# Attention scores of a small language tower: one head per bank in 32-row tiles, in place of one sequence per bank over block-diagonal copies

**Profile.** One profiled execution on the slowest core, in us unless ns is written; L12 is line 12 of the kernel. 1 busy time (PEld: TensorE's weight loads), 2 busy tenths in 40 slices (PEclk: granted clock), 3 DMA queues, 4 the chain that ended last, 5 costly groups with the idle time before them and its releaser, 6 DMA issues.

```text
span 578.5 us, 14228 instructions
## 1 busy us (share of the span) xinstructions
PE 491.0 (85%) x4100; PEld 378.9 (65%) x4100; DVE 443.3 (77%) x1757; ACT 411.5 (71%) x694; POOL 378.1 (65%) x571
## 2 busy tenths in 40 slices
PE   0778689998989999999999899999899899988644
PEld 0445467776767777776677777777677677765543
DVE  5256577886887888888778788877878788887887
ACT  1326577877878887887778788887788688866730
POOL 6566465776667767777666666766766767542575
PEclk9989889998999999999989999999999899989855
DMA  4145444544454545455444545444444445433344
GB/s 99 22 81 118 101 105 91 103 109 100 105 113 103 104 104 107 104 106 112 89 92 105 106 110 113 95 104 97 110 93 92 100 107 112 105 92 93 74 103 115
DMA packets 89634, 57.74 MB, mean 100 GB/s; under 512 B 27408, under 2 KB 79248, under 8 KB 89488
## 3 DMA queue, kind: packets, MB, share of 16 engines
q1 hardware_dynamic: 83472, 47.55, 33.2%
q0 software_dynamic: 6144, 9.97, 12.5%
HBM read 11.08 MB, written 4.19 MB: 26 GB/s over the span
## 4 chain that ended last, share of the span: by engine, by line
PE 38%; ACT 17%; issue 16%; DVE 11%; POOL 8%; another core or an unknown queue 4%; SPq 2%; DMA 1%; ACTq 1%; DVEq 0%; POOLq 0%
PE psum L924 5%; PE psum L861 4%; PE psum L945 4%; PE psum L917 4%; ACT L520 3%; PE psum L968 3%; POOL G L344 3%; POOL rs L355 3%; PE psum L943 3%; ACT L527 3%; PE psum L897 2%; PE psum L931 2%; ACT q_mask L498 2%; ACT o_t L459 2%
## 5 line engine op out<-in xcount | busy, mean ns | idle before, releaser
L344 POOL DMA_INDIRECT G<-table,idx x128 | 126.6, 989 | 61.2 <-issue 58.9
L355 POOL TENSOR_TENSOR rs<-rs,minus_half 128x4 f32<-128x4 f32 x96 | 100.9, 1051 | 16.7 <-POOL rs L352 10.0
L669 DVE TENSOR_REDUCE neg_max<-psum 128x4 f32<-128x512 f32 x128 | 83.4, 673 | 1.4 <-PE psum L917 1.4
L837 PE MATMUL psum<-wt,hid 128*128 128x64 f32 x512 | 66.6, 286 | 9.0 <-ACT hid L520 8.6
L761 DVE SCALAR_TENSOR_TENSOR R<-t,rs,u 128x64 f32 (+1 forms) x128 | 52.3, 467 | 24.5 <-POOL rs L412 24.5
L837 PEld LDWEIGHTS psum<-wt,hid 128*128 128x128 f32 x512 | 62.9, 200 | 12.2 <-ACT hid L520 12.1
L527 ACT ACTIVATE prob<-psum 128x512 f32<-128x512 f32 x128 | 69.8, 613 | 0.9 <-PE psum L880 0.6
L352 POOL TENSOR_SCALAR rs<-mv 128x4 f32<-128x4 f32 x96 | 22.8, 237 | 70.5 <-DVE mv L580 67.1
L585 DVE TENSOR_SCALAR x<-R,mv,rs 128x64 f32 (+1 forms) x256 | 62.4, 308 | 4.9 <-POOL rs L355 4.9
L520 ACT ACTIVATE hid<-psum,wt 128x512 f32<-128x512 f32 x64 | 40.5, 684 | 28.6 <-remote 20.0
L878 PE MATMUL psum<-max_row,ones_r 128*128 128x512 f32 x128 | 54.4, 425 | 0.6 <-issue 0.4
(11 more groups left out here) (116 smaller groups left out, 1148.9 us busy)
## 6 DMA issues: line engine op xcount, KB each, us to landing
q_bd<-q_s SPq DMA_DIRECT2D x256, 64.0 KB
k_bd<-k_hi SPq DMA_DIRECT2D x128, 64.0 KB
k_pair<-k_hi SPq DMA_DIRECT2D x64, 128.0 KB
k_pair<-k_lo SPq DMA_DIRECT2D x64, 128.0 KB
out<-R SPq DMA_DIRECT2D x11, 256.0 KB, 3.1
G<-table,idx POOLq DMA_INDIRECT x128
wt<-packed SPq DMA_DIRECT2D x1, 1028.5 KB, 5.1
out<-R SPq DMA_DIRECT2D x2, 512.0 KB, 3.9
```

The lines of the kernel that those rows point to most:

```text
L344: pool.indirect_dma_start(G[par][:, b, :], None, table, bass.IndirectOffsetOnAxis(ap=idx[par][:, b:b + 1], axis=0),).then_inc(gathered[par ...
L355: pool.tensor_tensor(rs[:, :], rs[:, :], minus_half[:, :], ALU.pow).then_inc(S[dst], 1)
L669: dve.tensor_reduce(neg_max[:, HEADS * s:HEADS * s + HEADS], bank[SCORES[s]][:, :].rearrange("p (h k) -> p h k", h=HEADS), AX, ALU.max, ne ...
L837: last = mm(bank[ffn_bank(d) + 1][:, s * D:(s + 1) * D], hid[:, m, slot(s)[0]], w["w_2"][:, m * D:(m + 1) * D], start=(m == 0), stop=(m == 1))
```

**Starting point.**

| What | Before |
|---|---|
| Time, median of 3 (us) | 588.7 (579.99 to 597.07) |
| The profiled execution's time (us) | 580.27 |
| Its span (us) | 578.5 |
| TensorE busy (us, share of the span) | 491.0 (85%) |
| VectorE busy | 443.3 (77%) |
| ScalarE busy | 411.5 (71%) |
| GpSimd busy | 378.1 (65%) |
| Mean granted TensorE clock (share of full speed) | 0.947 |
| DMA queue of the loads, copies and stores: moved, share of 16 engines | 47.55 MB, 33.2% |

**Reference program.**

```python
q = heads((x @ Wq.T + bq).astype(jnp.float32))
k = heads((x @ Wk.T + bk).astype(jnp.float32))
v = heads((x @ Wv.T + bv).astype(jnp.float32))
attn = jnp.einsum('bhnd,bhmd->bhnm', q, k) * SCALE
attn = jax.nn.softmax(attn, axis=-1)
out = jnp.einsum('bhnm,bhmd->bhnd', attn, v)
```

**Patch.** A PSUM score bank now holds one head of all four sequences. Each product runs on the 32 rows of its head, as a tile at rows 0, 32, 64 or 96 of the array, and reads `q_s`, `k_hi` and `k_lo` as the projections left them; `q_s` has two buffers. The three copies, their DMAs, their zeroing and their semaphores are gone. A step has 16 products of 128 columns for the first scores where it had 4 of 512, and for the second it has 4 of 512 columns (maxima) and 32 of 128 where it had 4 of 512 and 8 of 256. The first scores now wait for all four exponentials of the group before, and the transposed scores start after the next group's `q_s` and `k_lo` are done.

```diff
-        q_s = sb("q_s", [P, GT], F32R)
-        q_bd = [sb(f"q_bd{p}", [P, GB, 2, 2, P], F32R) for p in range(2)]
-        k_pair = [sb(f"k_pair{p}", [P, 2, GT], F32R) for p in range(2)]
-        k_bd = sb("k_bd", [P, GB, HEADS, P], F32R)
+        q_s = [sb(f"q_s{p}", [P, GT], F32R) for p in range(2)]
...
-                    wait(sp, "st_ready", GB, c - 1)
-                    sp.dma_start(max_row[0:1, :, :].rearrange("p b (h q) -> p (b h) q", h=HEADS
-                                                              ).bitcast(F32),
+                    wait(sp, "st_ready", HEADS, c - 1)
+                    sp.dma_start(max_row[0:P:ROW, :].rearrange("h (b q) -> h b q", b=GB
+                                                               ).bitcast(F32),
                                  max_t[:, :].bitcast(F32)).then_inc(S["max_row_in"], 16)
-                if on(b):
-
-                    wait(sp, "kh_ready", 1, b)
-                    wait(sp, "s_ready", GB, b - 1)
-                    for h in range(HEADS):
-                        rows = slice(32 * h, 32 * h + 32)
-                        sp.dma_start(k_bd[rows, :, h, :].bitcast(F32),
-                                     k_hi[1 - odd][rows, :].rearrange("p (b k) -> p b k", b=GB
-                                                                      ).bitcast(F32)
-                                     ).then_inc(S["k_bd_in"], 16)
-
-                    wait(sp, "st_ready", GB, b - 2)
-                    for pair in range(2):
-                        rows = slice(64 * pair, 64 * pair + 64)
-                        sp.dma_start(k_pair[1 - odd][0:64, pair, :].bitcast(F32),
-                                     k_hi[1 - odd][rows, :].bitcast(F32)
-                                     ).then_inc(k_pair_in[1 - odd], 16)
-
-                    wait(sp, "qs_ready", 1, b)
-                    for h in range(HEADS):
-                        rows = slice(32 * h, 32 * h + 32)
-                        for part in range(2):
-                            to = slice(64 * part + 32 * (h % 2), 64 * part + 32 * (h % 2) + 32)
-                            sp.dma_start(q_bd[1 - odd][to, :, h // 2, h % 2, :].bitcast(F32),
-                                         q_s[rows, :].rearrange("p (b q) -> p b q", b=GB
-                                                                ).bitcast(F32)
-                                         ).then_inc(q_bd_in[1 - odd], 16)
-                    wait(sp, "kl_ready", 1, b)
-                    for pair in range(2):
-                        rows = slice(64 * pair, 64 * pair + 64)
-                        sp.dma_start(k_pair[1 - odd][64:P, pair, :].bitcast(F32),
-                                     k_lo[1 - odd][rows, :].bitcast(F32)
-                                     ).then_inc(k_pair_in[1 - odd], 16)
...
-                    if on(b - 2):
-                        act.wait_ge(k_pair_in[1 - odd], (half + odd) * 64)
-                    ends(act, "k_bd_in", 64, b - 2)
+                    ends(act, "st_ready", HEADS, b - 2)
...
-                for s in range(GB):
+                for h in range(HEADS):
                     if on(c):
                         ends(act, "pv_ready", 1, c - 1)
-                        wait(act, "st_ready", GB, c, s + 1)
-                        act.activation(prob[:, s, :, :].rearrange("p h q -> p (h q)"),
-                                       bank[SCORES[s]][:, :], ACT.Exp, scale=SCALE
-                                       ).then_inc(S["prob_ready"], 1)
-                    if s == 0 and on(e) and not late(i):
+                        wait(act, "st_ready", HEADS, c, h + 1)
+                        act.activation(prob[:, :, h, :],
+                                       bank[h].rearrange("p (b q) -> p b q", b=GB),
+                                       ACT.Exp, scale=SCALE).then_inc(S["prob_ready"], 1)
+                    if h == 0 and on(e) and not late(i):
...
-            for tile in q_bd:
-                dve.memset(tile[:, :, :, :, :].bitcast(F32), 0.0)
-            dve.memset(k_bd[:, :, :, :].bitcast(F32), 0.0).then_inc(bd_zeros_ready, 1)
...
-            def maxima(c, seqs):
-
-                for s in seqs:
-                    wait(dve, "s_ready", GB, c, s + 1)
-                    dve.tensor_reduce(neg_max[:, HEADS * s:HEADS * s + HEADS],
-                                      bank[SCORES[s]][:, :].rearrange("p (h k) -> p h k", h=HEADS),
+            def maxima(c, heads):
+
+                for h in heads:
+                    wait(dve, "s_ready", HEADS, c, h + 1)
+                    dve.tensor_reduce(neg_max[:, GB * h:GB * h + GB],
+                                      bank[h].rearrange("p (b k) -> p b k", b=GB),
                                       AX, ALU.max, negate=True).then_inc(S["max_ready"], 1)
...
-                    if on(c):
-                        dve.wait_ge(q_bd_in[odd], half * 128 + 128)
-                    ends(dve, "s_ready", GB, b - 1)
-                    dve.scalar_tensor_tensor(by_row(q_s[:, :]), two_banks(Q_BANKS), w["b_q"],
+                    ends(dve, "st_ready", HEADS, b - 2)
+                    dve.scalar_tensor_tensor(by_row(q_s[1 - odd][:, :]), two_banks(Q_BANKS), w["b_q"],
...
-                                  V[1 - odd][:, s, h, :], prob[:, s, h, :],
+                                  V[1 - odd][:, s, h, :], prob[:, slot(s)[1], h, :],
...
-            def scores_t(c, odd, seqs):
-
-                for s in seqs:
-                    tok, at = slot(s)
-                    mm(bank[SCORES[s]][:, :], ones_r[:, :], max_row[:, s, :], start=True, stop=False)
-                    for pair in range(2):
-                        last = mm(bank[SCORES[s]][:, pair * 2 * P:(pair + 1) * 2 * P],
-                                  k_pair[odd][:, pair, tok],
-                                  q_bd[odd][:, at, pair, :, :].rearrange("p h q -> p (h q)"),
-                                  start=False, stop=(pair == 1))
-                    last.then_inc(S["st_ready"], 1)
+            def shifts():
+
+                for h in range(HEADS):
+                    rows = slice(ROW * h, ROW * h + ROW)
+                    mm(bank[h][:, :], ones_r[rows, :], max_row[rows, :], start=True, stop=False,
+                       tile_position=(ROW * h, 0))
+
+            def scores_t(odd, at):
+
+                tok = slice(at * P, (at + 1) * P)
+                for part in (k_hi, k_lo):
+                    for h in range(HEADS):
+                        rows = slice(ROW * h, ROW * h + ROW)
+                        last = mm(bank[h][:, tok], part[odd][rows, tok], q_s[odd][rows, tok],
+                                  start=False, stop=(at == GB - 1 and part is k_lo), tile_position=(ROW * h, 0))
+                        if at == GB - 1 and part is k_lo:
+                            last.then_inc(S["st_ready"], 1)
...
-                    wait(pe, "k_bd_in", 64, c)
-                    ends(pe, "qs_ready", 1, c)
-                    for s in range(GB):
-                        wait(pe, "prob_ready", GB, c - 1, s + 1)
-                        tok, at = slot(s)
-                        mm(bank[SCORES[s]][:, :], q_s[:, tok],
-                           k_bd[:, at, :, :].rearrange("p h k -> p (h k)"), start=True, stop=True
-                           ).then_inc(S["s_ready"], 1)
+                    wait(pe, "kh_ready", 1, c)
+                    wait(pe, "qs_ready", 1, c)
+                    wait(pe, "prob_ready", HEADS, c - 1)
+                    for at in range(GB):
+                        tok = slice(at * P, (at + 1) * P)
+                        for h in range(HEADS):
+                            rows = slice(ROW * h, ROW * h + ROW)
+                            last = mm(bank[h][:, tok], q_s[odd][rows, tok], k_hi[odd][rows, tok],
+                                      start=True, stop=True, tile_position=(ROW * h, 0))
+                            if at == GB - 1:
+                                last.then_inc(S["s_ready"], 1)
...
                     wait(pe, "max_row_in", 16, c)
-                    pe.wait_ge(q_bd_in[odd], half * 128 + 128)
-                    pe.wait_ge(k_pair_in[odd], half * 64 + 64)
-                    scores_t(c, odd, (0,))
                     wait(pe, "qs_ready", 1, c + 1)
-                    scores_t(c, odd, (1,))
-                if on(c):
                     wait(pe, "kl_ready", 1, c + 1)
-                    scores_t(c, odd, (2,))
-                    if type(c) is int and c == NG - 1:
-                        coefficients(0)
-                    scores_t(c, odd, (3,))
+                    shifts()
+                    for at in range(GB):
+                        if at == GB - 1 and type(c) is int and c == NG - 1:
+                            coefficients(0)
+                        scores_t(odd, at)
```

More of the change, by code:

```diff
@@ L47 @@
 GT = GB * P
+ROW = P // HEADS
 KEEP = P // 2 - 1
@@ L134, in build @@
         max_t = sb("max_t", [GB * HEADS, P], F32R)
```

(22 more changed lines are left out.)

**Effect.** New time over old: 1.0685, so slower.

| What | Before | After |
|---|---|---|
| Time, median of 10 runs each (us) | 582.55 (579.99 to 597.07) | 622.54 (618.40 to 625.13) |
| The profiled execution's time (us) | 580.27 | 626.35 |
| Its span (us) | 578.5 | 624.5 |
| TensorE busy (us) | 491.0 | 520.1 |
| Mean granted TensorE clock (share of full speed) | 0.947 | 0.851 |

The change makes the kernel slower: the ratio to the kernel before is 1.0685, 95% interval 1.064 to 1.0731. The ratios in this document leave out runs more than 1.5% above the fastest run of the same kernel.

A forecast was written before the change was run, and what follows sets the result against it. The prediction took a ring of waits through all engines to set a step, TensorE holding 38% of the chain. From 588.7 us, - 10 - 6 (second product) + 7 - 7 gave 573 us, between 548 and 593.

The forecast's parts named there:

- So some 74 us leave TensorE: Score products on TensorE: 147.5 us busy before, 74 us in all after, so some 74 us of TensorE work go.
- Little of this lies on the path: Of the freed TensorE time, first scores hold 4% of the chain, 23 us; the second product's lines stay under 2%.
- The three score lines: TensorE's score products in the profile before: busy 54.4 + 51.4 + 41.7 = 147.5 us.
- The new price alone: Score products after, on TensorE: 48 x 39 ns + 425 ns for the maxima, 2.3 us a step, 74 us in all.
- 448 copy DMAs: DMAs of the copies the change removes: hardly waited for, 0.7 us before the first scores.
- the tiles run beside each other: 32-row tiles on TensorE: as the 64-row tiles do, so four tiles of 128 columns cost 39 ns each.
- tiles one after another: Slower case for the 32-row tiles on TensorE: 6.5 us a step in place of 4.6, about 650 us.
- -10 us for the first scores: First scores on TensorE, 4% of the chain or 23 us, are halved: -10 us.
- +7 us for their new wait: First scores now wait for the last exponential, three of which take 1.59 us on ScalarE: +7 us.
- The unknown queue: 4% of the chain, 23 us, hangs on it; less DMA traffic takes off a third: -7 us.

**Why the prediction was wrong.**

The forecast was 573 us, a gain on 588.7 us, the median of three runs; 622.54 us was measured, 40 us more than the 582.55 us that ten runs give for the kernel before. (Steps below are the 31 turns of the pipeline between the first transposition of the maxima and the last, read from the profiled executions.)

- **The main cause: TensorE's clock.** The change shortens TensorE's work by 1.26 us in a step whose length other engines set; TensorE is idle for longer (62.7 us of the 31 steps instead of 44.2), its granted clock falls to half speed (1.2 GHz) in 17 of 31 steps instead of 8, and the products behind the fall, which do lie on the path, take twice as long. 186 us of the span run at half speed against 61. Two experiments show it: with some 1.0 us a step of useless 32-row products put in front of the maxima products, the changed kernel took 592.4 us instead of 622.5, at a clock of 0.915 instead of 0.851; and the kernel before, with eight of its score products left out in each step (so that the transposed scores are missing from the result) and nothing else changed, went from 584.3 us, measured beside it, to 607.5. The Trainium skill, "TensorE: Matmul & The Clock Gate", Part 1, says that the throttled clock is the default and that activity of the array releases it; the trace agrees, with the clock at 0.851 where work was removed and 0.915 where it was added back.
- **The step of the prediction that failed** is "So some 74 us leave TensorE", followed by "Little of this lies on the path": time freed on TensorE and off the path was priced at nothing, and the sum has no term for the clock. It cost. A rough split, an estimate by the windows of the 31 steps: after, the 14 at full clock last 15.27 us in the mean and the 17 others 18.65, so the clock takes 17 x 3.38 = 57 us; before, 15.49 and 16.34, 8 x 0.85 = 7 us. 50 us of loss stand against 31 x 0.22 = 7 us of gain; that they add up to the 44 us by which the steps grew follows from the way they are formed. The split takes a step without a fall to last like the mean of the others, though the steps that fall hold TensorE's pause as well, and the step behind a fall is often long too (15.99 us at full clock).
- **The size of what was freed** was also off. The three score lines were added up to 147.5 us, though their records overlap. By the timeline the scores took 1.17 + 2.11 = 3.28 us a step before and 0.67 + 1.35 = 2.02 after: 32 x 1.26 = 40 us, not 74. The new price alone, forecast at 2.3 us, was close. The prediction also counted 448 copy DMAs where the page before lists 512 (256 + 128 + 64 + 64); no term of the sum hangs on that.
- **That the tiles run beside each other was right**, and the stated way to a slower kernel, tiles one after another (650 us), was not what happened: four 32-row products of 512 columns take 0.50 us, and the first 128-row product took 0.48. The ground given for it was weak, though: 64-row products of 256 columns were busy 155 ns each while one takes 434, but the records of products on all 128 rows overlap as well (201 ns each, 51.4 us for 256, while one takes 283). The Trainium skill, "TensorE: Matmul & The Clock Gate", Part 3, gives a measured speedup of 3.07 times for four row tiles at 512 columns; by that figure, an estimate, the four would take 4 / 3.07 = 1.3 times one product. The trace shows them as close to one, though the ends of matmuls are modelled.
- **That little lies on the path was right**: an undisturbed step lasts 14.73 us before and 14.62 after. The chain of waits shows what took up the saving. The first scores now wait for the last exponential, so the product behind them starts about as late. In the chain of the changed kernel (start, length):

```profile
312.48 0.59 ACT o_t L420
313.08 1.48 ACT prob L486 x3
...
314.60 0.67 PE psum L877 x15
...
315.33 1.10 PE psum L885 x2
```

  From the copy `o_t` to that last product, L885, it takes 2.85 us (312.48 to 315.33). In the undisturbed step before, the same stretch took 2.95 us (start, length):

```profile
307.04 0.59 ACT L459 ACTIVATE o_t<-psum 128x512 bf16<-128x512 bf16 x1
...
309.99 1.10 PE L924 MATMUL psum<-ig_in,wt 128*128 128x512 f32 x2 [0.28 <-DVE R L678]
```

  In other steps before at full clock it took as little as 2.60 us (275.22 to 277.82). So the forecast's -10 us for the first scores and +7 us for their new wait come near to cancelling, as the steps do (32 x 0.11 = 4 us of gain); neither number was measured by itself.
- **The unknown queue was no matter of the copies.** The chain of waits had 4% of the span, 23 us, on another core or an unknown queue, and a third of that was to go with the DMA traffic of the copies. The queue that carries the copies moved 5.58 MB instead of 47.55, and the wait stayed: its share of the chain is 5%, and ScalarE's idle time before the hidden layer's activation, put down to it, is 20.5 us, 20.0 before. In the changed kernel TensorE itself pauses in the middle of its score products, with nothing to wait for, while ScalarE and VectorE wait; these pauses make 8.8 us in 12 steps, from 182 us on in every second step, as the loop has two steps a turn. The Trainium skill, "Runtime: NRT & Kernel Launch", Instruction fetch mechanics, says that a taken branch to a target outside the instructions at hand makes the engine wait for a fetch. Once a turn agrees with that, but no run here tested it.

What stays open: with the 32-row work added the kernel still takes 1.3% more than before, at a clock of 0.915 against 0.947. Whether the rest is the clock alone was not tried; of the 11.9 us by which its 31 steps are longer, 7.2 lie in the second of them, while the pipeline fills (21.67 us at a clock of 0.68, 14.48 at 0.88 before), where TensorE waits 2.15 us for ScalarE's copy `o_t` instead of 0.88. Nor do these runs show which pause makes the clock fall: in the kernel before, TensorE waited 0.63 us for the hidden layer's activation in the step at 265.98 and 0.58 in the next, and only that next one lost clock (0.90).

**What to carry to other kernels.**

Work taken off a busy but not limiting TensorE need not be free; here it cost 40 us. First see what a step lasts at full clock and who sets it, then ask whether the freed time leaves TensorE idle, next to a pause above all, and price the products on the path at half speed as the way to lose. A granted clock that falls after a change, with undisturbed steps at full clock as long as before, is the sign; adding useless products for about as long as what was removed is a quick test.

**What was not expected of the hardware.**

Leaving eight score products a step out of the kernel before (some 0.95 us by their starts in the timeline) raised TensorE's own busy time from 491.0 to 498.3 us in the profiled executions:

```profile
PE 498.3 (82%) x3844; PEld 369.9 (61%) x3844; DVE 444.7 (73%) x1757; ACT 412.0 (68%) x694; POOL 379.1 (62%) x571
```

And adding 16 products a step, all in 32-row tiles, to the changed kernel lowered it from 520.1 to 507.7 us:

```profile
PE 507.7 (86%) x5764; PEld 392.4 (66%) x5764; DVE 440.3 (74%) x1754; ACT 413.1 (70%) x694; POOL 377.6 (64%) x571
```

Where the clock moves, TensorE's busy time says little of its work.
